# Turned softmax blocks carried through DRAM in place of SBUF to SBUF transfers

## What was changed

SyncE first stores the turned block to DRAM, with one store for each quarter of its partitions, waits for the four stores, and loads the block back with one transfer of 4 KB for each partition. Two DRAM buffers alternate. The turned buffer comes free when the stores have landed, and ScalarE waits for the one load in place of the sixteen transfers.

```diff
             for j in range(NT):
                 sp.wait_ge(blocks_turned, j + 1)
+                for a in range(NQ):
+                    sp.dma_start(turned_d[j % 2].rearrange("(b q) a f -> a q b f", b=NQ)[a],
+                                 turned[j % 2][a * Q:(a + 1) * Q, :, :, :].rearrange("q b t c -> q b (t c)")).then_inc(turned_out[j % 2], 16)
+                sp.wait_ge(turned_out[j % 2], 16 * NQ * (j // 2 + 1))
                 if j >= 2:
                     sp.wait_ge(pT_lo, j - 1)
-                for a in range(NQ):
-                    for b in range(NQ):
-                        sp.dma_start(pT_f[j % 2][b * Q:(b + 1) * Q, a, :, :],
-                                     turned[j % 2][a * Q:(a + 1) * Q, b, :, :]).then_inc(pT_in[j % 2], 16)
+                sp.dma_start(pT_f[j % 2][:, :, :, :].rearrange("p a t c -> p a (t c)"), turned_d[j % 2]).then_inc(pT_in[j % 2], 16)
...
-                    act.wait_ge(pT_in[j % 2], 16 * NQ * NQ * (j // 2 + 1))
+                    act.wait_ge(pT_in[j % 2], 16 * (j // 2 + 1))
...
                     if i >= 2:
-                        dve.wait_ge(pT_in[i % 2], 16 * NQ * NQ * (i // 2))
+                        dve.wait_ge(turned_out[i % 2], 16 * NQ * (i // 2))
...
+            args.append([nc.dram_tensor(f"turned_dram{i}", (P, P // 32, N // 4), _mybir.dt.float32).ap() for i in range(2)])
```

More of the change, by code:

```diff
@@ L125, with gnn_kernel @@
 NPROJ = len(PROJ)
-def gnn_kernel(nc, x_d, src_d, dst_d, wqT_d, wkT_d, wk_d, wq_d, bqrow_d, bkrow_d, u_d, wv_d, wT_d, bq_d, bk_d, bv_d, b_d, alpha_d, out_d):
+def gnn_kernel(nc, x_d, src_d, dst_d, wqT_d, wkT_d, wk_d, wq_d, bqrow_d, bkrow_d, u_d, turned_d, wv_d, wT_d, bq_d, bk_d, bv_d, b_d, alpha_d, out_d):
     with ExitStack() as ctx:
@@ L283, in gnn_kernel @@
         blocks_turned, pT_hi, pT_lo = sem("blocks_turned"), sem("pT_hi"), sem("pT_lo")
+        turned_out = [sem(f"turned_out{i}") for i in range(2)]
         pT_in = [sem(f"pT_in{i}") for i in range(2)]
```

## What the kernel has to compute

```python
h = jnp.maximum(_layernorm(x), 0.0)
q, k, v = h @ Wq + bq, h @ Wk + bk, h @ Wv + bv
adj = zeros((N, N)).at[src, dst].set(1.0)
a = q @ k.T / sqrt(512)
a = a * adj + (1.0 - adj) * -1e6
x = x + softmax(a, axis=-1) @ v
h = jnp.maximum(_layernorm(x), 0.0)
agg = segment_sum(h[src], dst, 1024) / maximum(deg, 1)[:, None]
return x + alpha * (agg @ W.T + b)
```

## Where the time went without the edit

| | before |
|---|---|
| median of 3 runs | 247.35 us (245.16 to 247.47) |
| the profiled execution's own time | 247.15 us |
| its span in the trace | 245.3 us |
| TensorE (PE) busy, mean granted clock | 229.8 us (94%), 0.979 |
| VectorE (DVE) busy | 171.1 us (70%) |
| ScalarE (ACT) busy | 80.8 us (33%) |
| chain that ended last, by engine | PE 61%, SyncE's queue 31% |
| issues of the transfers to pT_f | 128, of 32 KB each |

### One profiled run, no edit

The page is one execution under the profiler, slowest core; times in us unless marked ns, Lnnn a source line. Parts: engine busy times, 40 slices in busy tenths (PEclk is TensorE's granted clock), DMA queues, the critical chain, the costliest instruction groups (busy, mean ns, idle before and its releaser), DMA issues.

```text
span 245.3 us, 3305 instructions
## 1 busy us (share of the span) xinstructions
PE 229.8 (94%) x1226; PEld 185.0 (75%) x1226; DVE 171.1 (70%) x282; ACT 80.8 (33%) x143; POOL 75.9 (31%) x106
## 2 busy tenths in 40 slices
PE   8999999999999999969999999985659999999995
PEld 6476788888888888847888888863537888888885
DVE  5998999999989627769497698994524454055222
ACT  2589935834122222220323325143133102051000
POOL 4376218400000199701052716235144204100000
PEclk9999999999999999997999999999797999999999
DMA  6999000000000030112111221221214000001232
GB/s 208 331 391 382 19 21 26 0 3 0 0 3 0 3 88 5 48 51 54 51 50 47 54 52 50 54 54 47 53 27 171 0 0 3 3 0 43 88 114 100
DMA packets 13297, 16.51 MB, mean 67 GB/s; under 512 B 3168, under 2 KB 8288, under 8 KB 13152
## 3 DMA queue, kind: packets, MB, share of 16 engines
q1 hardware_dynamic: 12416, 15.88, 19.8%
q10 hardware_dynamic: 864, 0.40, 0.7%
HBM read 9.97 MB, written 2.10 MB: 49 GB/s over the span
## 4 chain that ended last, share of the span: by engine, by line
PE 61%; SPq 31%; issue 3%; DVE 2%; ACT 1%; DMA 1%; POOL 0%; DVEq 0%; POOLq 0%
SPq L351 31%; PE bank L847 18%; PE bank L1004 13%; PE bank L863 8%; PE bank L836 4%; PE bank L838 4%; PE bank L837 4%; PE bank L920 3%; PE bank L913 3%; PE bank L897 1%; PE bank L831 1%; PE bank L907 1%; DMA pT_f<-turned 1%; DVE turned L772 1%; ACT pr L525 1%
## 5 line engine op out<-in xcount | busy, mean ns | idle before, releaser
L836 PE MATMUL bank<-V_hi,pT_hi 128*128 128x512 f32 x64 | 26.6, 416 | 9.1 <-DVE pT_lo L766 9.1
L1004 PE MATMUL bank<-A,h_hi 128*128 128x512 f32 x64 | 26.0, 406 | 2.8 <-DVE pT_lo L766 2.8
L837 PE MATMUL bank<-V_lo,pT_hi 128*128 128x512 f32 x64 | 26.3, 412 | 0.0
L838 PE MATMUL bank<-V_hi,pT_lo 128*128 128x512 f32 x64 | 26.0, 406 | 0.0
L1004 PE MATMUL bank<-A,h_lo 128*128 128x512 f32 x64 | 25.9, 404 | 0.0
L586 DVE TENSOR_TENSOR ohL<-iotaL,lo_b 128x1024 bf16<-128x1024 bf16 x33 | 22.5, 683 | 3.8 <-PE bank L863 3.7
L766 DVE TENSOR_TENSOR pT_lo<-pT_f,pT_hi 128x1024 fp32r<-128x1024 f32 x8 | 10.7, 1343 | 20.6 <-ACT pT_hi L522 20.6
L590 DVE TENSOR_TENSOR ohW<-iotaW,key_b 128x1280 bf16<-128x1280 bf16 (+4 forms) x33 | 25.0, 758 | 0.0
L836 PE MATMUL bank<-hT_hi,GT_hi 128*128 128x512 f32 x64 | 25.0, 391 | 0.0
L838 PE MATMUL bank<-hT_hi,GT_lo 128*128 128x512 f32 x64 | 24.9, 389 | 0.0
L837 PE MATMUL bank<-hT_lo,GT_hi 128*128 128x512 f32 x64 | 24.9, 389 | 0.0
(11 more groups left out here) (132 smaller groups left out, 490.9 us busy)
## 6 DMA issues: line engine op xcount, KB each, us to landing
pT_f<-turned SPq DMA_DIRECT2D x128, 32.0 KB, 1.9
xs<-in_x SPq DMA_DIRECT2D x4, 512.0 KB, 8.7
out_dram<-o_sb SPq DMA_DIRECT2D x7, 256.0 KB, 2.0
wv_raw<-in_wv SPq DMA_DIRECT2D x1, 1024.0 KB, 12.1
wk_rows<-in_wk SPq DMA_DIRECT2D x1, 1024.0 KB, 13.1
wq_rows<-in_wq SPq DMA_DIRECT2D x1, 1024.0 KB, 11.5
wt_raw<-in_wT SPq DMA_DIRECT2D x1, 1024.0 KB, 5.1
wq_raw<-in_wqT SPq DMA_DIRECT2D x3, 256.0 KB, 8.1
```

The lines of the kernel that those rows point to most:

```text
L836: mm(out, lhs[0][a], rhs[0][b], start=(first and k == 0), stop=False)
L837: mm(out, lhs[0][a], rhs[1][b], start=False, stop=False)
L838: last = mm(out, lhs[1][a], rhs[0][b], start=False, stop=(final and k == len(pairs) - 1))
L1004: last = mm(bank[AGG_BANK[n]][:, :], h2[hl][:, h, m * P:(m + 1) * P], A[:, h, half * HALF:(half + 1) * HALF], start=(h == 0 and hl == 0), ...
```

## A guess before measuring

SyncE's issue queue was taken to bound the kernel, leaving TensorE idle 2.9 + 9.0 us and at low clock, some 15 us; with perhaps 1.5 and 1 us staying, 13.5 off 247.35 gave 233.8 us, between 229.5 and 240.

## Timing with the edit

The edit saved 4.2% of the run time.

The changed kernel takes 236.37 us (median of 4 runs, 235.78 to 236.70) against 247.05 us for the kernel before in the same comparison (4 runs, 245.16 to 247.47): a ratio of 0.958, 95% interval 0.9525 to 0.9634. The span of the profiled execution is 234.9 us, against 245.3 us.

A forecast was written before the change was run, and what follows sets the result against it.

The forecast's parts named there:

- The cause: Between scores and aggregation: TensorE idles 2.9 and 9.0 us at both ends, waiting for SyncE's queue of sixteen issues, 10.1 us.
- The condition on the queue: SyncE's queue: held per block for less than one TensorE round of two products, so it no longer sets the pace.
- The transfer: Turned block to filled pT_f: issues 2.5, last store 2.0, load issue 0.6, landing about 3; 8.1 us instead of 12.
- The strongest way to the other side: Stores and read back through DRAM: 8 us more, about 16 us per block, kernel about 251 us; slower by over 1%: 0.05.
- The first gap: TensorE before the first product, idle 2.9 us: perhaps 1.5 us stays, as VectorE takes its work in order.
- the last gap: TensorE's end stretch, 9.0 us idle: last block's work about as long as three remaining products, perhaps 1 us stays open.
- the forecast of 13.5 us: Whole kernel: of some 15 us of idle time and low clock, 13.5 us come off 247.35, giving 233.8 us.

## Afterwards

### Why the prediction was right, and where its sum was off

**The cause.** Before the change, SyncE's queue was what TensorE waited for at both ends of the attention: sixteen issues per block, one every 0.63 us, 10.1 us in all, and eight blocks behind one another without a pause from 96.33 to 180.2 us. The first gap hung on the first block alone, the last on all eight. The change cut the sixteen to four stores and a load, and the kernel went from 247.05 to 236.37 us. With the stores through DRAM cut into sixteen again, it took 241.22 us; with four transfers that never left SBUF (and left out the exchange between quarters), 235.98 us. So the shorter time for which a block occupies the queue made the gain, and DRAM was only a way to it. The Trainium skill, "DMA: Bandwidth & Descriptors", section "Rules for kernel authors", advises coalescing many small transfers into one large one, as under 64 KB one pays mostly overhead. The trace agrees: within SBUF, 32 KB landed 1.9 us after the issue and 128 KB, four times as much, after 2.4 us.

**The condition on the queue.** The prediction held that the queue no longer sets the pace because a block holds it for less than the two products of TensorE's round. The outcome was right, but the condition does not tell the two kernels apart: before the change too a block held the queue for 10.5 us on average, a little less than the round of 10.7. What the traces show in its place is that blocks can follow each other faster than a round, by 7.0 us at the start and 8.7 on average in the changed kernel, and that the queue before, once started, never waited for a block again. This is read from the traces, and no run changes the pace of the blocks alone.

**The transfer.** The prediction put a block at 8.1 us through DRAM in place of 12; the trace shows 7.7 for the last block in place of 11.3. It priced an issue of a store like one of the transfers before, at 0.63 us; the stores took 0.44 us as a rule. It had counted the landing from the end of an issue, and the trace counts it from the start. The saving was about right, 3.9 us against 3.6.

**The strongest way to the other side**, 16 us per block and 251 us in all through small stores and the trip back, did not occur: the last block took 7.7 us.

**The first gap.** It was to shrink from 2.9 us to about 1.5, because VectorE takes its work in order; it shrank to 0.9. The reason held: ScalarE's part of the first split was done at 104.53 us, and VectorE began its part at 106.49, directly behind the maximum of the third block. From the first issue until ScalarE took the first block up were 12.3 us before and 8.3 after; with the sixteen stores it was 13.0, and the gap 3.7 us. The low clock behind the gap (0.83 over 10 us) went to 1.00.

**The step that failed: the last gap.** The prediction let the last block's work and transfer run beside the three products that TensorE has left, and gave 1 us for what might stay open. 5.2 us stayed open, and 1.5 us of low clock behind them (0.92 over 19 us). It asked when the last block arrives, and not what stands ahead of it in ScalarE's queue. The block lay ready at 164.0 us; ScalarE began its split at 170.13, because the normalization of the block two rows earlier comes first in its program, and that waited for VectorE's sum (165.60 us, 3 us behind the end of the product that it needs), its statistics, and GpSimd. The block ahead of it was held up in the same way, so that TensorE stood idle twice, for 2.5 and 2.7 us. With only the last two splits moved ahead of that normalization, the kernel took 230.29 us and TensorE worked through the stretch at a granted clock of 1.00, so that not even the 1 us stayed open. VectorE's share of the last two splits had also been stretched, from 1.22 to about 2.16 us each, beside GpSimd's additions behind the normalization; an estimated 1.9 of the 5.2 us may be that, and it went with the same move. The same move in the kernel before made 246.86 us, no difference. So the sum took off 13.5 us where 10.7 came off; the move brings another 6.1 us, which the change had laid open and left.

**The size of the gain in the trace.** From the first score product to the aggregation the changed kernel is 9.3 us shorter; the profiled spans differ by 10.4 us. Another 1.2 us come from the stretch ahead of the first score product, which the change does not touch; no work of the change accounts for this much of the profiled gain, and perhaps of the measured one. It may be luck, and then the forecast of 13.5 us may have been further off than the times say.

### What to carry to other kernels

Where a DMA queue stands on the chain of waits with issue after issue, count what one piece of work holds the queue for, and compare that with the pace at which the pieces can come, on average and where they come fastest, and not only with the round of the engine that it feeds: here 10.5 us were less than the round of 10.7 and yet too long for pieces that can come 7.0 to 10.7 us apart. Fewer issues helped until the queue kept up; past that a transfer shorter by 3.4 us brought nothing. When a late arrival is cured, look at what stands ahead of its first consumer in that engine's program order, for it may have been covered by the lateness. A test is to move the consumer in both kernels: here it brought 6.1 us in the changed kernel and nothing in the one before.

### What the runs showed of the hardware

SyncE's time for an issue went by where the data went, and hardly by how much it was. SBUF to SBUF transfers held it for 0.59 us in the median, at 32 KB and at 128 KB; stores from SBUF to DRAM for 0.42 us at 32 KB and 0.43 at 128 KB; the 512 KB loads back for 0.34. What makes the difference was not tried. The Trainium skill, "DMA: Bandwidth & Descriptors", section "Issuing engines are not separate DMA queues", calls the sequencer's time to initiate a DMA usually small relative to the DMA itself. For one transfer here it is 0.59 us of 1.9, a third; sixteen in a row held the queue for 10.1 of 11.3 us, and the measurement decides.

VectorE's subtraction for pT_lo takes 1.22 us, and 2.16 in the changed kernel when an addition on GpSimd had begun shortly before it. VectorE's and GpSimd's timelines (start us, us):

```profile
162.73 2.16 DVE L768 TENSOR_TENSOR pT_lo<-pT_f,pT_hi 128x1024 fp32r<-128x1024 f32 x1 [2.04 <-ACT pT_hi L524]
```

```profile
162.55 1.26 POOL L448 TENSOR_TENSOR xs<-xs,h2f 128x512 f32<-128x512 f32 x1
```

GpSimd's addition ends at 163.81 us, and 163.81 + 1.22 = 165.0 is about where the subtraction ends (164.89). The Trainium skill, "SBUF — State Buffer", section "Who interferes with whom", says that a VectorE instruction with two SBUF inputs contends with a GpSimd one that reads SBUF, and that the order of issue decides which of them blocks. The trace agrees, within 0.2 us here: the later one waited for the other's end. In the kernel with the splits moved, where the last two subtractions ran at 1.22 and 1.19 us, other operations of the pair were stretched in their place.
